# Half A's queries and keys as seven-product pairs of 256 columns, and its norm and layout work rearranged

## The edit

Half A's queries and keys are computed in pairs of blocks. The two weight tiles of a pair and the two halves of the 512 tokens form a 2x2 by 2x2 block product, done by seven products of 8 matmuls with 256 columns instead of 32 matmuls with 512. VectorE makes four sums of weights for each pair and, once, four differences of activations. ScalarE copies partial sums between banks, and VectorE adds the last two pieces. Half A's activations and its query, key and value weights become float16. Of each query block, and of the first 12 key blocks, only 256 columns pass through GpSimd; ScalarE writes the others straight into the layout. VectorE's first norm of half B is cut into pieces (two of statistics, two of the norm for each block of 128 tokens), which begin in the values' stage. The loads of half A's residual move to half B's query blocks. The two sets of four banks alternate with set 1 first.

```diff
-LN1_AT = {4: AT["q", 0, 0] + 1, 5: AT["q", 0, 0] + 4, 6: AT["q", 0, 0] + 9, 7: AT["q", 0, 0] + 12}
+FIRST_T_AT = {8 + k: k for k in range(4)}
+XRES_AT = (3, 6, 9, 12)
+LN1_PIECES = {4: (5, 5, 7, 7), 5: (12, 12, 14, 14), 6: (16, 20, 24, 26), 7: (30, 34, 38, 42)}
+LN1_RSTD = {4: 6, 5: 13, 6: 22, 7: 36}
+K_STAGED = 12
+LAID_A = NCH + K_STAGED
...
+            def split_block(r):                     # TensorE
+                s = bank_set(r)
+                w1, w2 = q_weights(r, 0), q_weights(r, 1)
+                def group(bank, weights, acts, start):
+                    for c in range(8):
+                        ins = e.matmul(bank[:, 0:256], weights[:, 128 * c:128 * (c + 1)], acts[:, c],
+                                       start=(start and c == 0), stop=(c == 7), skip_group_check=True)
+                    ins.then_inc(a_mm, 1)
...
+                if r < 2:
+                    e.wait_ge(v_ev, 15)
+                    e.wait_ge(l1_ev, 8)
+                else:
+                    e.wait_ge(qk_ev, 2 * (r - 1))
+                    e.wait_ge(qk_dv, 2 * (r - 1))
...
+                group(al[s], w1[:, 0:1024], q_acts("11"), True)
+                e.wait_ge(a_sw, 4 * r + 1)
+                e.wait_ge(a_ts, 2)
+                group(ep[s], q_sums(r, 1), q_acts("T1"), True)
+                e.wait_ge(a_cp, 4 * r + COPY_P1)
+                e.wait_ge(a_sw, 4 * r + 2)
+                e.wait_ge(a_ts, 3)
+                group(be[s], q_sums(r, 2), q_acts("T2"), False)
+                group(al[s], w1[:, 1024:2048], q_acts("21"), False)
+                e.wait_ge(a_cp, 4 * r + COPY_U2)
+                e.wait_ge(a_sw, 4 * r + 3)
+                group(be[s], q_sums(r, 3), q_acts("T3"), False)
+                e.wait_ge(a_sw, 4 * r + 4)
+                group(ga[s], q_sums(r, 4), q_acts("22"), False)
+                e.wait_ge(a_cp, 4 * r + COPY_U3)
+                e.wait_ge(a_ts, 4)
+                group(be[s], w2[:, 1024:2048], q_acts("T4"), False)
...
-                        ins = e.matmul(bank[:, :], act[hf][:, tok:tok + 128],
-                                       w_slot(w)[:, 512 * (c % 4):512 * (c % 4 + 1)],
+                        lhs, rhs = (act[1], ws[w % NSLOT]) if hf else (act16[0], ws16[w % NSLOT])
...
+            def split_out(r, k):                    # ScalarE
+                bank, product = ((al, P2), (be, P4))[k]
+                e.wait_ge(a_mm, 7 * r + product)
+                e.activation(q_out(r, k, 0), bank[bank_set(r)][:, 0:256], AF.Copy).then_inc(qk_ev, 1)
+            def split_copies(r):
...
+                e.activation(be[s][:, 0:256], al[s][:, 0:256], AF.Copy).then_inc(a_cp, 1)
+                if r >= 1:
+                    split_out(r - 1, 1)
+                e.wait_ge(a_mm, 7 * r + P5)
...
+                e.activation(q_c5[s][:, :], ep[s][:, 0:256], AF.Copy).then_inc(a_cp, 1)
+                e.wait_ge(a_mm, 7 * r + P6)
+                e.activation(ga[s][:, 0:256], be[s][:, 0:256], AF.Copy).then_inc(a_cp, 1)
+                e.wait_ge(a_mm, 7 * r + P7)
+                e.activation(q_c3[s][:, :], be[s][:, 0:256], AF.Copy).then_inc(a_cp, 1)
+                split_out(r, 0)
...
+            def split_sums(r):                      # VectorE
...
+                e.tensor_tensor(q_sums(r, 1), a21, a22, ALU.add).then_inc(a_sw, 1)
+                e.wait_ge(a_sw, 4 * r + 1)
+                e.tensor_tensor(q_sums(r, 2), q_sums(r, 1), a11, ALU.subtract).then_inc(a_sw, 1)
+                e.wait_ge(a_sw, 4 * r + 2)
+                e.tensor_tensor(q_sums(r, 3), a11, a21, ALU.subtract).then_inc(a_sw, 1)
+                e.tensor_tensor(q_sums(r, 4), a12, q_sums(r, 2), ALU.subtract).then_inc(a_sw, 1)
+            def split_adds(r):
...
+                    e.tensor_tensor(q_out(r, k, 1), bank[:, 0:256], copied[:, :], ALU.add).then_inc(qk_dv, 1)
...
+                if r is not None and i % 2 == 0:
+                    if r < 15:
+                        split_sums(r + 1)
+                    split_adds(r)
...
-                    e.tensor_copy(qt[hf][:, :].rearrange("p (t h) -> p h t", h=H)[:, i], qst[i % 2][:, :]
-                                  ).then_inc(q_lay, 1)
+                    laid = (qt if kind == "q" else kt)[hf][:, :].rearrange("p (t h) -> p h t", h=H)[:, i]
+                    if hf == 0:
+                        e.wait_ge(qk_dv, qk_count(n))
+                        e.tensor_copy(laid[:, 256:512], qst_a[i % 4][:, :]).then_inc(q_lay, 1)
...
```

More of the change, by code:

```diff
@@ L110, with staged_in_q @@
 STG_ORDER = ((0, 0), (0, 1), (1, 1), (1, 0))
-LN1_AT = {4: AT["q", 0, 0] + 1, 5: AT["q", 0, 0] + 4, 6: AT["q", 0, 0] + 9, 7: AT["q", 0, 0] + 12}
+FIRST_T_AT = {8 + k: k for k in range(4)}
+XRES_AT = (3, 6, 9, 12)
+LN1_PIECES = {4: (5, 5, 7, 7), 5: (12, 12, 14, 14), 6: (16, 20, 24, 26), 7: (30, 34, 38, 42)}
+LN1_RSTD = {4: 6, 5: 13, 6: 22, 7: 36}
+LN1_LOAD = {6: 8, 7: 17}
+K_STAGED = 12
+LAID_A = NCH + K_STAGED
+def staged_in_q(m):
+    return m < LAID_A
 def parts_at(n, part):
@@ L129, in after_wo, with split_of @@
     return None
+def split_of(n):
+    kind, hf, i = BLOCKS[n]
+    return (n - AT["q", 0, 0]) // 2 if hf == 0 and kind in "qk" else None
 def weight_tiles():
@@ L147 @@
 W0 = len(TILES)
+TRANSPOSE_AT = {b: next(w for w in range(8, W0) if TILES[w - 8][3] >= LN1_PIECES[b][3] + 2) for b in range(4, 8)}
 TILE_OF = {}
@@ L162, in build_program @@
     wv_d = nc.dram_tensor("wv", [NCH, 128, DIM], BF16, kind="ExternalInput").ap()
+    wq16_d = nc.dram_tensor("wq16", [NCH, 128, DIM], F16, kind="ExternalInput").ap()
+    wk16_d = nc.dram_tensor("wk16", [NCH, 128, DIM], F16, kind="ExternalInput").ap()
+    wv16_d = nc.dram_tensor("wv16", [NCH, 128, DIM], F16, kind="ExternalInput").ap()
     wo_d = nc.dram_tensor("wo", [NCH, 128, DIM], BF16, kind="ExternalInput").ap()
@@ L242, in build_program @@
           for k in range(2)]
+    q_t = [place("q_t%d" % k, 2048, F16, at=at_x + 4096 * k) for k in range(3)]
+    q_t1 = place("q_t1", 2048, F16, at=at_k + 4096)
+    q_sw = [[place("q_sw%d%d" % (k, j), 1024, F16, at=at_x + 12288 + 6144 * k + 2048 * j) for j in range(3)]
+            for k in range(2)]
+    q_c5 = [place("q_c5%d" % k, 256, F32, at=at_x + 24576 + 1024 * k) for k in range(2)]
+    q_c3 = [place("q_c3%d" % k, 256, F32, at=at_x + 26624 + 1024 * k) for k in range(2)]
+    qst_a = [place("qst_a%d" % k, 256, BF16, at=at_x + 28672 + 512 * k) for k in range(4)]
     amx = place("amx", 32, F32)
@@ L277, in build_program @@
     l1_in = {b: sem("ln1_transposed%d" % b) for b in range(4, 8)}
+    a_mm, a_cp, a_sw, a_ts = (sem("first_pair_products"), sem("first_pair_copies"), sem("first_pair_weight_sums"),
+                              sem("first_act_sums"))
+    qk_dv = sem("first_pair_added")
     v_ev, qk_ev, q_lay = sem("v_evicted"), sem("qk_evicted"), sem("q_laid")
@@ L313, in tile_read, with ran @@
             return v_qt, VB_TILES.index(w) + 1
-        return blk_mm, TILES[w][3] + 1
+        return ran(TILES[w][3])
+    def ran(n):
+        r = split_of(n)
+        if r is not None:
+            return a_mm, 7 * (r + 1)
+        return blk_mm, sum(1 for m in range(n + 1) if split_of(m) is None)
     def w_slot(w):
@@ L324, in act_block @@
     def act_block(b):
-        return act[b // 4][:, :].rearrange("p (c t) -> p c t", c=NCH)[:, :, 128 * (b % 4):128 * (b % 4 + 1)]
+        t = act16[0] if b < 4 else act[1]
+        return t[:, :].rearrange("p (c t) -> p c t", c=NCH)[:, :, 128 * (b % 4):128 * (b % 4 + 1)]
     def x1_chunk(hf, c):
@@ L354, in build_program, with q_weights, q_sums, bank_set @@
     ep = [po[1][:, :], pd[2][:, :]]
+    def q_weights(r, k):
+        return ws16[TILE_OF[AT["q", 0, 0] + 2 * r + k][0] % NSLOT]
+    def q_sums(r, k):
+        if k == 3:
+            return q_weights(r, 1)[:, 0:1024]
+        return q_sw[r % 2][{1: 0, 2: 1, 4: 2}[k]][:, :]
+    def bank_set(r):
+        return 1 - r % 2
+    def q_acts(which):
+        if which in ("T1", "T2", "T3", "T4"):
+            return {"T1": q_t1, "T2": q_t[0], "T3": q_t[1], "T4": q_t[2]}[which][:, :].rearrange("p (c t) -> p c t", c=8)
+        row, col = int(which[0]) - 1, int(which[1]) - 1
+        t = act16[0][:, :].rearrange("p (c t) -> p c t", c=NCH)
+        return t[:, 8 * row:8 * (row + 1), 256 * col:256 * (col + 1)]
+    def q_out(r, k, col):
+        m = 2 * r + k
+        if col == 1 and staged_in_q(m):
+            return qst_a[m % 4][:, :]
+        out = (qt if m < NCH else kt)[0][:, :].rearrange("p (t h) -> p h t", h=H)
+        return out[:, m % NCH, 256 * col:256 * (col + 1)]
     def p_slot(n, k):
@@ L410, in tile_in @@
                     e.wait_ge(*tile_read(w - NSLOT))
-                dst = ws16[w % NSLOT] if kind in "gu" else w_slot(w)
-                e.dma_start(dst[:, :], w_dram[kind][i]).then_inc(w_in[w % NSLOT], 16)
+                first = kind in "qkv" and BLOCKS[TILES[w][2]][1] == 0
+                dst = ws16[w % NSLOT] if first or kind in "gu" else w_slot(w)
```

(170 more changed lines are left out.)

1 line of the change is left out of this document (added).

## The computation

```python
x = x + attn(layernorm(x))          # x: 8192 tokens x 2048
x = x + ffn(layernorm(x))

# attn
q = split_qk(x @ Wq.T) * SCALE      # 2048 x 2048 weights; 32 half-heads of 64
k = split_qk(x @ Wk.T)
v = (x @ Wv.T)                      # 16 heads of 128
att = softmax(einsum('bnqd,bnkd->bnqk', q, k))
diff = att[:, :, :H, :H] - lam * att[:, :, H:, H:]
out = rms_norm(einsum('bnah,bhnd->bnad', diff, v)) * (1.0 - LAM_INIT)
return out @ Wo.T + bo

# ffn
h = silu(x @ w_gate) * (x @ w_up)   # 2048 -> 8192
return keep_2_of_4(h) @ w_down      # 8192 -> 2048
```

## The kernel as it stood

| | |
|---|---|
| time, median of 3 | 1717.28 us (1715.94 to 1768.77) |
| the profiled execution: time, span | 1716.58 us, 1715.2 us |
| spans of the 8 cores | 1706.5 to 1715.2 us |
| TensorE busy | 1676.6 us, 98% |
| VectorE, ScalarE, GpSimd busy | 1022.0, 489.6, 204.7 us |
| granted TensorE clock, mean of each core | 0.998 to 1.000 |
| chain that ended last | TensorE 91%, VectorE 4%, DMA 3% |
| 60 to 190 us: TensorE busy | 129.4 of 130 us |
| DMA in 60:100, 100:130, 130:160, 160:190 us | 197, 256, 230, 217 GB/s |

### Its profile

The page is one execution under the profiler, slowest core; times in us unless marked ns, Lnnn a source line. Parts: engine busy times, 40 slices in busy tenths (PEclk is TensorE's granted clock), DMA queues, the critical chain, the costliest instruction groups (busy, mean ns, idle before and its releaser), DMA issues.

```text
span 1715.2 us, 26505 instructions; the slowest of 8 cores (1706.5 to 1715.2 us)
## 1 busy us (share of the span) xinstructions
PE 1676.6 (98%) x8780; PEld 770.6 (45%) x8876; DVE 1022.0 (60%) x1568; ACT 489.6 (29%) x712; POOL 204.7 (12%) x269
## 2 busy tenths in 40 slices
PE   6999999999999999999999999999999999999998
PEld 3444444444444444444444444444444444444443
DVE  4040266388775465435367778557777755878755
ACT  3125565523453111000122223122222212222211
POOL 1171334310100101001000000210000111000021
PEclk9999999999999999999999999999999999999999
DMA  9597768676857657446522226982223686222296
GB/s 293 186 247 236 226 189 235 202 229 206 252 173 234 196 152 203 149 152 197 154 98 74 99 75 199 234 230 95 78 99 99 202 238 199 78 95 77 84 253 226
DMA packets 96436, 297.69 MB, mean 174 GB/s; under 512 B 19888, under 2 KB 20144, under 8 KB 94384
## 3 DMA queue, kind: packets, MB, share of 16 engines
q1 hardware_dynamic: 79312, 236.20, 46.1%
q0 software_dynamic: 16992, 59.78, 10.9%
HBM read 247.71 MB, written 37.75 MB: 166 GB/s over the span
## 4 chain that ended last, share of the span: by engine, by line
PE 91%; DVE 4%; DMA 3%; issue 2%; ACT 1%; SPq 0%; DVEq 0%; POOL 0%; ACTq 0%; POOLq 0%
PE pd L638 35%; PE pd L690 17%; PE lg L690 14%; PE po L690 10%; PE pm L690 7%; PE pd L624 5%; DMA ws<-wd 1%; DMA x1A<-xt 1%; DVE tcb L985 1%; DMA kd<-kB 1%; PE lg L586 1%; PE pd L556 0%; PE po L597 0%; PE pd L654 0%; PE pm L605 0%
## 5 line engine op out<-in xcount | busy, mean ns | idle before, releaser
L638 PE MATMUL pd<-act,ws 128*128 128x512 bf16 (+1 forms) x2524 | 559.3, 380 | 4.4 <-issue 2.0
L638 PEld LDWEIGHTS pd<-act,ws 128*128 128x128 bf16 (+1 forms) x2560 | 249.0, 98 | 297.7 <-issue 2.9
L532 POOL DMA_DIRECT2D acc<-stg x64 | 34.7, 542 | 570.5 <-DVE stg L1143 502.6
L624 PE MATMUL pd<-ws,act 128*128 128x512 bf16 x437 | 97.7, 379 | 0.9 <-issue 0.4
L690 PE MATMUL po<-act,ws 128*128 128x512 f16 x384 | 90.7, 379 | 0.0
L690 PE MATMUL pd<-act,sw 128*128 128x512 f16 x384 | 90.7, 379 | 0.0
L690 PE MATMUL lg<-actt,ws 128*128 128x512 f16 x384 | 90.7, 379 | 0.0
L690 PE MATMUL pm<-act,ws 128*128 128x512 f16 x384 | 90.7, 379 | 0.0
L690 PE MATMUL pd<-actt,ws 128*128 128x512 f16 x384 | 90.7, 379 | 0.0
L638 PE MATMUL pd<-hid,ws 128*128 128x512 bf16 x406 | 89.9, 379 | 0.5
L1224 DVE TENSOR_TENSOR hid<-gs,pd 128x512 bf16<-128x512 f32 x32 | 21.9, 685 | 94.1 <-PE pd L638 94.1
(11 more groups left out here) (212 smaller groups left out, 2428.5 us busy)
## 6 DMA issues: line engine op xcount, KB each, us to landing
ws<-wg SPq DMA_DIRECT2D x80, 512.0 KB, 4.3
ws<-wu SPq DMA_DIRECT2D x80, 512.0 KB, 4.3
ws<-wd SPq DMA_DIRECT2D x80, 512.0 KB, 5.9
ws<-wv SPq DMA_DIRECT2D x48, 512.0 KB, 6.2
stg<-acc SPq DMA_DIRECT2D x96, 256.0 KB, 8.0
ws<-wq SPq DMA_DIRECT2D x32, 512.0 KB, 6.1
ws<-wk SPq DMA_DIRECT2D x32, 512.0 KB, 5.5
ws<-wo SPq DMA_DIRECT2D x32, 512.0 KB, 5.2
```

The source lines that it names most:

```text
L532: e.dma_start(dst, stg[STG_SLOT[t]][:, :]).then_inc(st_out[STG_SLOT[t]], 16)
L624: ins = e.matmul(bank[:, :], act[hf][:, tok:tok + 128], w_slot(w)[:, 512 * (c % 4):512 * (c % 4 + 1)], start=(c == 0), stop=(c == NCH - 1))
L638: ins = e.matmul(bank[:, :], lhs[:, 128 * c:128 * (c + 1)], rhs, start=(c == 0), stop=(c == NCH - 1))
```

## Expected

TensorE alone was taken to bound the pair stage: 13 us gained over 16 pairs, less 1.6 us for the copy chain and 1.5 us for filling, draining and half B's later start, about 10 us, giving 1707 us (1701 to 1719).

## Timing with the edit

About level: a run takes 0.45% less time than it did.

| | before | after |
|---|---|---|
| time, median of 7 | 1717.28 us | 1708.81 us |
| ratio, with its 95% interval | | 0.9955 (0.9941 to 0.9969) |
| mean span of the 8 cores in the profiled execution | 1710.2 us | 1703.8 us |
| first query product, mean over the cores (latest) | 77.3 us (79.1) | 78.9 us (81.7) |
| from there to the first attention logits, mean | 121.0 us | 112.0 us |

What follows compares the result with a forecast made beforehand.

Steps and rivals of the forecast that it cites:

- 32 such matmuls, 7.01 us: Query and key stage before the change: two blocks take 32 matmuls of 512 columns at 219 ns, 7.01 us on TensorE.
- About 111 ns at 256 columns, 6.2 us a pair: Pair stage: a line through 56 and 219 ns gives this pace for 56 matmuls, 0.8 us less a pair.
- I allow 0.1 us a pair: Pair stage: allowance for ScalarE's copies and scattered output, which must fit in 2.7 us before the seventh product.
- Filling and draining, 1 to 2 us: Ends of the pair stage, with half B's later start on its banks: a cost of 1 to 2 us, once.
- fits, without much room: Pair stage: VectorE's four sums and two adds, 3.5 us a pair, plus norm pieces, fit beside GpSimd's two 1.2 us copies.

## Review

### Why the prediction was right, and where a term was off

The forecast was 1707 us (1701 to 1719); the median was 1708.81 us, 8.5 us less than before instead of 10. The main cause of the gain is the one forecast: for each pair of blocks TensorE runs 56 matmuls of 256 columns where it ran 32 of 512, in a stage that TensorE bounds. The stage from half A's first query product to the first attention logits went from 121.0 to 112.0 us. With an eighth group of eight matmuls put back into each of the 16 pairs, a pair went from 6.30 to 7.18 us and the kernel's ratio to the one before from 0.9955 to 1.0045.

- **"32 such matmuls, 7.01 us" was too long.** The forecast took 219 ns for a matmul from a piece of the chain with 49 recorded matmuls in 10.74 us. These pieces follow each other every 10.79 us, which is 50 matmuls of 216 ns: a record is missing in each. Pieces with all 16 of a block read 3.45 us, 216 ns each, and the 35 blocks from the first query product to the first logits took 121.0 us, 560 matmuls of 216 ns. Two blocks are 6.91 us. That is 0.1 us a pair, 1.6 us of the sum: the gain was 0.78 us a pair, where the forecast had 0.8 by taking both paces too long.
- **"About 111 ns at 256 columns, 6.2 us a pair" was near.** Seven groups of eight matmuls, 0.875 us each, are 109 ns a matmul and 6.13 us a pair. Two matmuls of 256 columns so take 219 ns, where one of 512 takes 216: halving the columns costs almost nothing. The Trainium skill's page "TensorE: Matmul & The Clock Gate", section "Wait — 56ns, not 53.3ns?", gives for back-to-back matmuls the columns at 2.4 GHz and about 2.5 ns more each. An estimate by that page is 109.2 ns for 256 columns and 215.8 ns for 512, and both of this case's paces agree.
- **"I allow 0.1 us a pair" for the copy chain was 0.16 us, and at another place.** The forecast feared a chain of ScalarE's, a scattered output (measured: 1.3 us) between the first and the third copy. That chain came just in time: the groups from the fourth to the seventh took 3.52 us, where 4 x 0.875 is 3.50. The wait was at the third group, for the first copy alone. From the end of the first group it took 0.15 us to the start of this copy, 0.37 us for the copy, and 0.33 us more to the third group's weight load, which leads its matmul by 0.1 us. That doesn't fit into the second group's 0.875 us. In those 0.33 us TensorE stepped through two more waits that were already met. When the wait on the copy was put last and a needless one dropped, the load followed the copy by 0.11 us, and five of the eight cores took 109.2 to 109.8 us for the stage instead of 111.6 to 111.9. In the kernel's time this gain could not be told from the spread.
- **"Filling and draining, 1 to 2 us" was 0.5 us.** 16 pairs of 6.30 us and half B's three blocks of 3.46 us are 111.2 us of the 111.7 that a core took which did not start late. The first pair alone, at 6.61 us, is 0.3 us of the rest.
- **VectorE beside GpSimd "fits, without much room": it did.** Of a pair's four sums of weights single ones stretched from 0.69 us to between 0.98 and 1.18 us, beside GpSimd's copies, with no wait of TensorE on VectorE. The Trainium skill's page "SBUF — State Buffer", section "SBUF: two separate sides", says that VectorE and GpSimd share one pair of ports as a lock, taken by one instruction at a time, when VectorE reads two SBUF inputs. The trace agrees in that sums stretch (0.98 us mean for the first of a pair, 0.68 for the fourth). It doesn't show a sum waiting for a whole copy: one that began 0.12 us into two copies of 2.44 us together took 1.10 us. No run here took GpSimd's copies away. How little room there is was seen with all pieces of the norm moved into the pair stage: two waits of TensorE behind them, 1.2 to 2.4 us each, made the stage 2.9 us longer.
- **Missed altogether: the start of the stage, 1.6 us.** The forecast looked for the cost of the earlier norm at VectorE and put its DMA traffic at nothing. The cost came by way of that traffic: a transpose of half B's normed tokens now ran in the middle of the values' stage, and on core 7 value stores and the first query weights landed in 15 us, instead of 6 us with it moved. Two cores began their pairs at 81.0 and 81.7 us, where none had been later than 79.1. With this transpose and the next one alone moved later (by 28 and 10 us on core 7), the 1 MB token load staying early, all cores began by 78.7 us, 77.5 on average. That the two transposes are the cause is shown; that it is the first of them is argued, from a value store of 16.91 us that core 7 waited for and that was issued long before the second.

The sum, by means over the cores: 16 x (6.91 - 6.13) = 12.5 us gained, 2.7 us lost to the waits ahead of each pair's third group, 0.5 us at the ends of the stage, 0.3 us more on the late cores, which is the stage's 9.0 us; then 1.6 us lost at its start, and 1.0 us in the rest of the kernel. That last one is most likely no part of the change: the four variants timed in the experiments had 1511.2 to 1512.4 us there, the kernel before 1511.9, and in the changed kernel one core with a granted clock of 0.995 had 1520.6 us, the other seven 1511.8 on average. Over all executions counted the mean span moved by 8.1 us, where one profiled execution each shows 6.4. The medians moved by 8.5. The forecast allowed 3.1 us for losses and 5.1 came. That the total still came out within 2 us is luck in part: the 1 us allowed too much for filling and draining covered some of the late start, for which it had no term.

### What to carry to other kernels

A seven-product pair still pays at 256 columns if TensorE is the only bound, but a copy between banks now has one group of 0.875 us to hide in, where it has 1.73 us with 512 columns: put the wait that ends last at the end of the list of waits, and drop those that a first pass has already met. When side work is moved to a stage with idle engines, look at what it puts into the DMA queues there: here transposes made the next stage start 1.4 us later on average, and the norm's arithmetic and token load, which stayed early when the transposes were moved, cost nothing that showed. And take a pace from pieces whose records are complete.

### What the runs showed that was not expected

- A wait that is already met isn't free when it stands behind one that blocks. On core 2 the load of weights followed the end of a copy by 0.11 us with no wait behind the copy's, 0.22 us with one (copy to 108.09 us, load at 108.31) and 0.33 us with two. The case with one wait is another copy of the same pair; the case with none is the kernel in which the wait on the copy was put last.
- A DMA transpose of 128x2048 values can slow what runs beside it. From 50 to 80 us on core 7 the mean rate was 180 GB/s at a DMA share of 1.10 with it, and 229 GB/s at a share of 0.75 with it moved to 78.79 us. Four of the eight cores showed hardly any slowing: their query weights landed in 5.8 to 7.6 us with it, 6.8 to 7.7 without.
- A late start can cost twice. On the changed kernel's core 7, after 5.2 us without work, TensorE's granted clock read 0.50, which is the lower of its two levels, 1.2 GHz (the window in us, PE, PEld, DVE, ACT and POOL busy, clock, DMA share, GB/s):

```profile
82.00:84.00 2.00, 2.00 (x12) 1.34 (x11) 1.79 (x4) 0.29 (x1) 0.54 (x1) 0.50 1.06 387
```

  The first group of eight matmuls took 1.86 us instead of 0.87, and that core's stage 112.7 us instead of 111.7. On core 2, after 2.3 us without work, the clock read 1.00 throughout and the stage took 111.7 us.
- GpSimd's layout copies didn't get cheaper in sum. One takes 2.36 us for 512 columns and 1.51 us for 256; with the first 12 key blocks added there are 28 of them, busy for 36.6 us, where the 16 of before took 37.7 us.
